# A two-layer graph attention kernel: GpSimd issues the first adjacency loads after the first quarter of x instead of the third

## What was changed

GpSimd's wait ahead of its first adjacency load names another semaphore: that of the first quarter of x and no longer that of the third. The loads, their order and everything else stay.

```diff
-            pool.wait_ge(x_in[2], 16)
+            pool.wait_ge(x_in[0], 16)
             load_adj(range(24 + RING))
             reduce_tops(0)
             load_adj(range(24 + RING, ALL))
```

## The computation

```python
def layer(x, adj, W, a):                 # layer 1 uses W.T
    h = jnp.maximum(_layernorm(x, axis=-1), 0.0)
    Wh = h @ W
    e = (Wh @ a[:64])[:, None] + (Wh @ a[64:])[None, :]
    e = jax.nn.leaky_relu(e, negative_slope=0.2)
    scores = jnp.where(adj > 0, e, NEG_INF)
    attention = jax.nn.softmax(scores, axis=1)
    return x + jax.nn.elu(attention @ Wh)
```

## The kernel as it stood

| what | value |
|---|---|
| median of 3 runs | 1325.22 us |
| profiled execution, its span | 1324.15 us, 1322.4 us |
| busy: VectorE, TensorE, ScalarE, GpSimd | 91%, 86%, 84%, 24% |
| chain that ended last: TensorE, VectorE, DMA | 36%, 23%, 21% |
| VectorE `convert` (L728), waits for the stream | 512 x 423 ns, 56.3 us |
| GpSimd's loads (L670), waits for `pack` (L1226) | 512 x 638 ns, 335.6 us |

### Profiler output for the unedited kernel

The page is one execution under the profiler, slowest core; times in us unless marked ns, Lnnn a source line. Parts: engine busy times, 40 slices in busy tenths (PEclk is TensorE's granted clock), DMA queues, the critical chain, the costliest instruction groups (busy, mean ns, idle before and its releaser), DMA issues.

```text
span 1322.4 us, 47568 instructions
## 1 busy us (share of the span) xinstructions
PE 1142.1 (86%) x20810; PEld 1107.7 (84%) x20810; DVE 1202.2 (91%) x2079; ACT 1116.2 (84%) x1347; POOL 318.6 (24%) x520
## 2 busy tenths in 40 slices
PE   2739999989988999898999752999899999999997
PEld 2529988889888998888989642999899989999997
DVE  6699989989899898998999869989999999999997
ACT  2287998988988898798898746999999999999995
POOL 4345445544445454444430000000000000000000
PEclk9759999999999999999999985999999999999999
DMA  9999999999999999999993020000101010000001
GB/s 170 213 221 209 210 216 210 208 216 210 215 209 209 214 209 215 204 209 215 198 203 76 17 59 0 2 27 2 35 2 34 2 35 10 26 15 22 18 3 25
DMA packets 126831, 158.46 MB, mean 120 GB/s; under 512 B 58912, under 2 KB 59040, under 8 KB 126624
## 3 DMA queue, kind: packets, MB, share of 16 engines
q0 software_dynamic: 73728, 134.25, 54.6%
q1 hardware_dynamic: 52896, 21.11, 6.9%
HBM read 285.25 MB, written 4.26 MB: 219 GB/s over the span
## 4 chain that ended last, share of the span: by engine, by line
PE 36%; DVE 23%; DMA 21%; issue 7%; ACT 4%; POOL 1%; DVEq 0%; ACTq 0%; SPq 0%
PE psum L1334 33%; DMA stream<-in_adj_dram 20%; DVE toggle L989 5%; DVE work L994 5%; DVE work L958 4%; DVE stream L728 2%; ACT stream L593 2%; PE psum L1226 2%; DVE toggle L971 2%; ACT toggle L576 2%; PE psum L1314 1%; POOL stream L670 1%; PE psum L1248 0%; ACT sums L593 0%; DVE work L826 0%
## 5 line engine op out<-in xcount | busy, mean ns | idle before, releaser
L576 ACT ACTIVATE toggle<-s_row,steep_d 128x1024 uint8<-128x1024 f32 x907 | 962.9, 1160 | 83.8 <-PE psum L1334 83.0
L1334 PE MATMUL psum<-parts_d,toggle 128*128 128x130 f16 x8192 | 974.6, 222 | 55.2 <-DVE work L994 54.6
L1334 PE MATMUL psum<-parts_g,work 128*128 128x130 f16 x8192 | 973.7, 221 | 0.0
L1334 PEld LDWEIGHTS psum<-parts_d,toggle 128*128 128x128 fp8e4 x8192 | 800.2, 98 | 63.2 <-DVE work L994 57.0
L1334 PEld LDWEIGHTS psum<-parts_g,work 128*128 128x128 fp8e4 x8192 | 807.9, 99 | 6.7 <-issue 1.9
L670 POOL DMA_DIRECT2D stream<-in_adj_dram x512 | 317.3, 638 | 352.7 <-PE psum L1226 335.6
L989 DVE TENSOR_TENSOR toggle<-work,toggle 128x1024 int32<-128x1024 int32 x256 | 311.5, 1217 | 17.6 <-ACT toggle L576 14.7
L994 DVE TENSOR_TENSOR work<-work,toggle 128x1024 int32<-128x1024 int32 x256 | 311.1, 1215 | 0.8
L728 DVE TENSOR_SCALAR stream<-stream 128x1024 bf16<-128x1024 bf16 x512 | 209.6, 423 | 57.7 <-DMA stream<-in_adj_dram 56.3
L958 DVE TENSOR_SCALAR work<-words 128x1024 uint16<-128x1024 uint16 (+1 forms) x512 | 188.4, 420 | 0.9 <-PE psum L1334 0.8
L1226 PE MATMUL psum<-pack_w,stream 128*128 128x8 bf16 x4096 | 128.7, 167 | 43.5 <-DVE stream L728 41.1
(11 more groups left out here) (134 smaller groups left out, 319.9 us busy)
## 6 DMA issues: line engine op xcount, KB each, us to landing
stream<-in_adj_dram POOLq DMA_DIRECT2D x512, 256.0 KB, 16.2
s_row<-s_scratch SPq DMA_DIRECT2D x16, 512.0 KB, 5.8
toggle<-in_x_dram SPq DMA_DIRECT2D x4, 512.0 KB, 6.8
x_tile<-in_x_dram SPq DMA_DIRECT2D x8, 256.0 KB, 17.6
x_scratch<-y_tile SPq DMA_DIRECT2D x8, 256.0 KB, 15.6
stream<-x_scratch SPq DMA_DIRECT2D x4, 512.0 KB, 5.6
stream<-x_scratch SPq DMA_DIRECT2D x8, 256.0 KB, 4.4
out_dram<-stream SPq DMA_DIRECT2D x7, 256.0 KB, 2.6
```

What stands on the lines that cost most here:

```text
L576: ins = nc.scalar.activation(tog[L][:, c % TOG, j, :], row, ACT.Relu, scale=STEEP, bias=steep_d[:, t:t + 1])
L1334: ins = nc.tensor.matmul(psum[:, bank, COLS[third]:COLS[third + 1]], mask.bitcast(FP8), parts[e][:, t, :, :].rearrange("p k h -> p (k h)") ...
```

## Expected

The prediction took layer 0 to be bound by the adjacency stream's DMA; 1325.2 us plus about 4 us of lost stream time, late masks absorbed, gave 1329 us, range 1323.8 to 1334.

## On the chip

The kernel now needs 0.72% more time.

The changed kernel takes 1333.94 us (median of 4 runs, 1332.75 to 1335.54) against 1324.43 us for the kernel before (4 runs): a ratio of 1.0072, 95% interval 1.0054 to 1.0090. It is slower by about 9.5 us. The profiled execution took 1332.75 us, with a span of 1331.0 us.

The account below looks back on a forecast made before the run.

Parts of the forecast that it names:

- the holding back of x: At the start of layer 0, x packets taking turns with adjacency packets wait until 16 loads, 20 us of stream, are used up.
- Which quarters: In layer 0's preparation, x[2] was to land near 34 us and the first convert, at 20.13 before, to come near 37.
- the sum: Whole kernel: 1325.2 us plus 4 us of lost stream time in layer 0 gives 1329 us.
- The first dry stretch: Early in layer 0's adjacency stream, the DMA engines were to run dry from about 35.5 to 39.5 us.
- The hole at 16 us: Before the adjacency stream, engines 0.62 busy in that microsecond; with half empty ones beside it, an early start gains about 1 us.
- the later start of the masks: Layer 0's masks start about 11 us later, absorbed by some 50 us of compute engines' waits for the stream.
- the lost stream time: Layer 0's adjacency stream loses about 4 us that is not absorbed and adds to the kernel's time.

## Looking back

### Why the prediction was right in direction and short in size

**The main cause.** The adjacency stream loses about 10.6 us in three dry stretches, near 38, 72 and 121 us, in which the DMA engines move far less than their usual 209 GB/s, because VectorE's preparation is late by 14 us, and it is late because the fourth quarter of x lands at 36.8 us, when the 16 adjacency loads of the ring have all gone by. The kernel took 1333.9 us where it had taken 1324.4. With only four loads issued early it took 1325.4 us, 1.0 us over before. With the stream's start as in the kernel before, and VectorE held up by 18 us of idle work ahead of its first convert instead, it took 1340.1 us and showed the same three stretches.

**Slower, by the holding back of x: right.** I had argued that small x packets and adjacency packets take turns, so x waits until the ring is used up. From 18 to 34 us the two queues moved 1571 and 1575 packets, as many of the one as of the other. A quarter of x is 512 KB / 256 bytes = 2048 packets. A load of the stream is 73,728 / 512 = 144 packets, so 16 loads are 2304, of which 247 had gone by 15 us, when the fourth quarter's turn came. The remaining 2057 last as long as the 2048 of x, so the quarter left over when the stream begins waits for the whole ring. "DMA: Bandwidth & Descriptors" of the Trainium skill says, under queues, rings and completion order, that each DMA engine round-robins between its queue rows at packet granularity; this trace agrees in that the counts are equal, which gave the x queue 0.40 MB while the stream got 2.87 MB. How many of the profile's packets go in one turn, the counts do not show.

**Which quarters: wrong in detail.** I had the third quarter of x landing near 34 us and the first convert near 37. The third quarter was centred from 17.98 us and the first convert ran at 20.57 us. It was the fourth quarter and `waug` that came at 36.8 and 37.0 us. The first slot was freed near 38 us all the same, so this did not change the sum.

**The first dry stretch: right.** I had the engines dry from 35.5 to 39.5 us, about 4 us lost; they were dry from about 35.8 to 40.5 us, 4.8 us lost. The hole at 16 us, 1.1 us, was won back as said.

**The step that failed: the sum stopped at the first dry stretch.** I took the later start of the masks, "about 11 us", to be absorbed, and only "the lost stream time, about 4 us" to count. That late masks are absorbed is right: with 64 steps packed ahead instead of 56 in the kernel before, the first mask came 9.9 us later and the time was 1324.2 us, unchanged. But the late preparation also delays the places where slots come free, and with 16 slots the stream cannot go past them. GpSimd's program reduces the maxima of layer 0 ahead of load 40, and so holds back that load and those after it until the reduction is done, at 72.4 us where it was 58.3, and the stream is dry for 3.2 us near 72 us. The 56 steps packed ahead and the 16 slots allow 72 loads, two more come as the first chunk of masks begins, and load 74 comes only at 121.2 us where it was 108.3, and the stream is dry for another 3.7 us. My term of 4 us measured 10.6 us: 4.8 + 3.2 + 3.7 less the 1.1 us won.

**The range: luck.** The sum gave 4 us; 9.5 us were measured, and 12.9 us when both kernels were run again. The first median, 1333.94 us, lies just under the upper end of my range, 1334, and the second, 1336.57 us, over it. That the range held the first is owed to its width, not to the sum.

**The holes are not independent costs.** In a kernel with the change and `waug` on ScalarE's queue (1337.4 us), VectorE was made to convert five more steps ahead of the late quarter, so that eight slots came free early. The first hole was filled at 38 us, came back at 46 us, and the kernel took 1336.1 us. I should have followed the stream to its last hard stop, load 74, behind the first chunk of masks. It was issued 12.9 us late. The stream of before had 0.9 MB, about 4.3 us at 209 GB/s, still in hand at that point (18.49 of the 19.40 MB of 74 loads had moved), and the stream after the change had none (19.39 MB had moved). An estimate from these rows is 12.9 - 4.3 = 8.6 us, and the some 2 us more that the rate took to come back after the issue (18 and 43 GB/s in the microseconds from 121 and 122 us) bring it to the 10.6 us measured.

**One part stays open.** With 64 steps packed ahead on top of the change the last hole went and layer 0 ended 3.2 and 3.7 us sooner in two pairs of traces, but the median of the whole was 0.3 us lower in one comparison, of runs taken apart, and 2.9 us lower in the other, side by side.

### What to carry to other kernels

Where two queues get equal numbers of packets from the DMA engines, as here (1571 and 1575 in 16 us), a transfer of small rows advances about one row for each large packet of its neighbour: count packets, not bytes, and start the bulk stream only when the small transfers that free its buffers are nearly in. A delay at the start of a ring-buffered stream is not paid at the first dry spot alone: follow each point at which the ring can stop the stream, and take its lateness there, less the loads that were still in hand before, plus the time that the rate takes to come back. The largest of these counts. In the changed kernel it is the last; with only four loads early it is the first, as load 74 was but 1.3 us late and the stream had already lost 2.3 us near 21 us. A late consumer costs nothing as long as the stream is never dry: 9.9 us of it cost nothing here.

### What the runs showed of the hardware

The DMA engines do not lose much rate when 256-byte packets are mixed with the stream's: together the queues moved 205 GB/s from 18 to 34 us, against 210 GB/s for the stream without x in the kernel before, which is 0.4 us over 16 us. The stream itself moved 2.87 MB in that time, where it had moved 3.35 MB; the rest was x, which has to be moved in any case.

A copy of 33 KB behind the fourth quarter took 25.6 us to land in the changed kernel, from its issue; issued on ScalarE's queue beside the same 16 loads it landed after 6.6 us, and TensorE went on at 17.2 us instead of 37.0.

Layer 1, whose code is the same in all kernels, varied by more than the change of interest in one comparison. From its first to its last mask it took 488.9 us in the changed kernel and 498.6 us in the first run with 64 packed. In that run three of the nine stretches of 50 us from 850 us on show a mean granted clock of 0.93 of the full 2.4 GHz, as this one; the changed kernel shows none under 0.97.

```profile
950.00:1000.00 50.00, 48.61 (x798) 47.86 (x799) 44.48 (x62) 43.08 (x42) 0.00 (x0) 0.93 0.01 3
```

What let the clock fall there is not known from these traces.
